# Attention groups written out instead of looped, softmax inverses by small DMAs, loads in five pieces, a new TensorE order

## What was changed

The 16 groups are written out, with constants in all waits. The four stages of `norm` on VectorE (transpose, reciprocal, copy, transpose) give way to a chain over the sync engine's queue: a DMA gathers four rows of 512 sums onto a 128 x 16 tile, VectorE inverts that, a DMA writes the inverses to DRAM, and another reads them back, each row to 32 partitions. The loads of the group after next come in five pieces, one at each score step, from the eighth step after a group's last block. The row stores of a block's maxima are four DMAs instead of eight. TENSOR_ORDER is another string with the same counts of letters, MAX_AHEAD is 87, and `evac` comes after the later of a block's last `V` and last `U`.

```diff
-NORM_STAGES = 4
 SHIFT_STAGES = 4
-SPLIT_STEPS = 2
+AFTER = {1: ("gather",), 3: ("invert",), 4: ("scatter", 0), 5: ("scatter", 1), 7: ("split",)}
+RELOAD_AT = max(AFTER) + 1
...
-MAX_AHEAD = 130
+MAX_AHEAD = 87
...
+        def end(group, qb):
+
+            ended[group, qb] += 1
+            if ended[group, qb] == 2:
+                put(group, "evac", qb)
+                norms.append([0, group, qb])
...
                     put(period, "tile", k // G)
+                    for s in norms:
+                        s[0] += 1
+                        if s[0] in AFTER:
+                            put(s[1], AFTER[s[0]][0], s[2], *AFTER[s[0]][1:])
+                        if s[0] >= RELOAD_AT and s[2] == NQB - 1:
+                            put(s[1], "reload", s[0] - RELOAD_AT)
+                    norms = [s for s in norms if s[0] < RELOAD_AT + NQB]
...
-        def over_groups(eng, body):
-
-            body(At(eng, None, -1), [s for s in sched if s[0] == 1])
-            body(At(eng, None, 0), [s for s in sched if s[0] >= 0])
-            with eng.Fori(0, NGROUP // B - 1) as i:
-                for k in range(1, B + 1):
-                    body(At(eng, i, k), sched)
-            body(At(eng, None, NGROUP - 1), [s for s in sched if s[0] <= 0])
-            body(At(eng, None, NGROUP), [s for s in sched if s[0] == -1])
+        def over_groups(body):
+
+            for g in range(-1, NGROUP + 1):
+                body([(g + off, *item) for off, *item in sched if 0 <= g + off < NGROUP])
...
+                        for b in range(P // DH):
+                            dst = qs[g % B][KD:KS, qb, :, :].rearrange("r h (t b i) -> r b (h t) i", t=TT, b=P // DH)
+                            sp.dma_start(dst[:, b], mrows[b * DH:(b + 1) * DH, qb % 2, :]).then_inc(rows_in[qb], 16)
+                    if kind == "reload" and g + B < NGROUP:
+
+                        wait(sp, raw_done, (g + 1) * 2 * NQB)
+                        load(g + B, s[0])
+                    if kind == "gather":
+
+                        qb = s[0]
+                        wait(sp, raw_done, g * 2 * NQB + 2 * (qb + 1))
+                        wait(sp, inverted, g * NQB + qb)
+                        sp.dma_start(sums_in[:, :], sraw[0:P:DH, qb % 2, :]).then_inc(gathered, 16)
+                    if kind == "scatter" and s[1] == 0:
+                        qb = s[0]
+                        wait(sp, inverted, g * NQB + qb + 1)
+                        sp.dma_start(rsum_dram[qb % 2, :, :], rsum[:, :]).then_inc(rsum_out, 16)
+                    if kind == "scatter" and s[1] == 1:
+
+                        qb = s[0]
+                        wait(sp, rsum_out, 16 * (g * NQB + qb + 1))
+                        wait(sp, ctx_ready, 3 * (g * NQB + qb - 2) + 1)
+                        sp.dma_start(rden[:, qb % 2, :], rsum_rows[qb % 2]).then_inc(spread[qb % 2], 16)
...
+                    if kind == "invert":
+                        n = g * NQB + s[0]
+                        wait(dve, gathered, 16 * (n + 1))
+
+                        wait(dve, rsum_out, 16 * n)
+                        nc.vector.reciprocal(rsum[:, :], sums_in[:, :]).then_inc(inverted, 1)
```

More of the change, by code:

```diff
@@ L17 @@
+import collections
 from contextlib import ExitStack
@@ L655 @@
 LOWEST = -3.3e38
-MAX_AHEAD = 130
+MAX_AHEAD = 87
+VALUES_BEHIND, SUMS_BEHIND = 0, 0
 TENSOR_ORDER = """
[L658 to L662, removed]
+SMSMMMSMMSSMSMMSMSVSMSSUSSSMVSMSSMSSMVMSMSMSUMMSUSMVUMMSMSSMVSMSMMSVSMSMMSSMSUSMSMSMSVMSMMSSVSSM
+MSUMMSSMVSSSMUMSSMVSMSSMMVSMVSMSUSMMSUUMMSMSSMVSMMSVMSSMMSVMSSMSMMVMSMSMSVMMSSMMSUSMMSVSSSMUMSSM
+MUSSMMMUSSVMSMSSVSSMSMVSSSMMMSSUMSSSMVSSMMMVSSMSUMSMSMSVUUMMSSMSMVMSMMSSMVMSUMMMSSSVMSMSMSUSMMMS
+SMSMVSMSSVMSMUMSMMVMSSUMMSVMMSSMSMVMSSSMMVMMSMSSMVMSMSMSMSUSMSMMSVMSMSSVMMSVMSMVSMSMUSMMVSMUMUMU
+MVUM
 """
@@ L671, in group_schedule @@
     out = []
[L672 to L675, removed]
+    shifts, norms = [], []
+    ended = collections.Counter()
+    for period in range(4):
+        at = {"S": 0, "M": MAX_AHEAD, "V": -VALUES_BEHIND, "U": -SUMS_BEHIND}
+        keep = period == 3
         def put(group, *item):
@@ L686, in group_schedule @@
                 if k % G == G - 1:
[L687 to L691, removed]
-                    put(period, "tile", k // G)
+                    put(period, "tile", k // G)
+                    for s in norms:
[5 more added lines that the diff above has]
+                    norms = [s for s in norms if s[0] < RELOAD_AT + NQB]
             if x == "M":
@@ L702, in group_schedule @@
                     shifts.append([1, group, MAXIMA[j][0]])
[L703 to L709, removed]
-            if x == "V":
-                put(period, "values", k)
-            if x == "U":
[L713 to L717, removed]
+            if x == "V":
+                group, step = period + k // n_v, k % n_v
+                put(group, "values", step)
+                qb, kt = STEPS[step]
+                if kt == TT * (qb + 1) - 1:
+                    end(group, qb)
+            if x == "U":
+                group, n = period + k // n_u, k % n_u
+                put(group, "sum", n)
+                qb = UNITS[n][0]
+                if n == n_u - 1 or UNITS[n + 1][0] != qb:
+                    end(group, qb)
     return out
@@ L727, in phase_b @@
     LOADS = 3 * NQB + 3 + 1
+    rsum_dram = nc.dram_tensor("sum_inverses", [2, P, G * TB // P], F32, kind="Internal").ap()
+    rsum_rows = [rsum_dram[s].rearrange("(h j) i -> h (j i)", h=G).unsqueeze(1).broadcast_to([G, DH, TB]) for s in range(2)]
     KD = 3 * DH
@@ L746, in phase_b @@
         sraw = sb("sraw", [P, 2, TB], F32)
-        sums_t = sb("sums_t", [P, TB // DH, DH], F32)
-        rsum = sb("rsum", [P, TB // DH], F32)
+        sums_in = sb("sums_in", [P, G * TB // P], F32)
+        rsum = sb("rsum", [P, G * TB // P], F32)
         rden = sb("rden", [P, 2, TB], F32)
@@ L761, in phase_b @@
         values_done, tile_added, sums_done = sem("values_done"), sem("tile_added"), sem("sums_done")
-        raw_done, norm_done, ctx_ready = sem("raw_done"), sem("norm_done"), sem("ctx_ready")
+        raw_done, inverted, ctx_ready = sem("raw_done"), sem("inverted"), sem("ctx_ready")
+        gathered, rsum_out = sem("gathered"), sem("rsum_out")
+        spread = [sem(f"spread{s}") for s in range(2)]
         ctx_stored = [sem(f"ctx_stored{s}") for s in range(2)]
@@ L767, in phase_b @@
         mx_ring = Ring(M_BANKS, B * N_M)
[L769 to L799, removed]
@@ L816, in ring_at, with load @@
-        def ring_at(at, off, n, j):
-            return (n if at.parity(off) == 0 else 0) + j
+        def over_groups(body):
+            for g in range(-1, NGROUP + 1):
+                body([(g + off, *item) for off, *item in sched if 0 <= g + off < NGROUP])
         N_SHIFT = NQB * SHIFT_STAGES
-        N_NORM = NQB * NORM_STAGES
         @block.sync
         def _(sp):
-            def load(g, u):
+            def load(g, piece):
+                u, head = g % B, g // B
                 tok = slice(u * T, (u + 1) * T)
-                for part, row in ((0, 0), (0, DH), (1, 2 * DH)):
-                    for qb in range(NQB):
-                        col = slice(u * T + qb * TB, u * T + (qb + 1) * TB)
+                if piece == 0:
+                    for part, row in ((0, 0), (1, DH), (0, 2 * DH)):
+                        sp.dma_start(ks[u][row:row + DH, :], k_dram[head, :, part, tok]).then_inc(group_in[u], 16)
+                    sp.dma_start(vs[u][:, :, :], v_dram[head, :, u * NKT:(u + 1) * NKT, :]).then_inc(group_in[u], 16)
+                else:
+                    qb = piece - 1
+                    col = slice(u * T + qb * TB, u * T + (qb + 1) * TB)
+                    for part, row in ((0, 0), (0, DH), (1, 2 * DH)):
@@ L831, in load @@
                         sp.dma_start(qs[u][row:row + DH, qb, :, :],
-                                     q_dram[g, :, part, col].rearrange("(h d) t -> d h t", h=G)
+                                     q_dram[head, :, part, col].rearrange("(h d) t -> d h t", h=G)
                                      ).then_inc(group_in[u], 16)
-                for part, row in ((0, 0), (1, DH), (0, 2 * DH)):
-                    sp.dma_start(ks[u][row:row + DH, :], k_dram[g, :, part, tok]).then_inc(group_in[u], 16)
@@ L836, in load, with body @@
-                sp.dma_start(vs[u][:, :, :], v_dram[g, :, u * NKT:(u + 1) * NKT, :]).then_inc(group_in[u], 16)
-            for u in range(B):
-                load(0, u)
+            for g in range(B):
+                for piece in range(1 + NQB):
+                    load(g, piece)
             sp.dma_start(c["w_out"][:, :, :, :], wo_pairs).then_inc(wo_in, 16)
-            def body(at, items):
-                for off, kind, *s in items:
-                    u = at.parity(off)
+            def body(items):
+                for g, kind, *s in items:
@@ L845, in body @@
                     if kind == "shift" and s[1] == SHIFT_STAGES - 1:
```

(109 more changed lines are left out.)

48 lines of the change are left out of this document (5 added, 43 removed).

## The program it belongs to

```python
xn = _layernorm(x, axis=-1)                      # x: 2 x 2048 x 1024, float32
s = _L0_attn_ref(xn, Wq, Wk, Wv, Wo)             # 32 query heads, 8 key/value heads of 32, causal
g = _silu(_L0_ffn_ref(xn, qw, sw, bias))
x = x + s * g
...
# within _L0_attn_ref, after rotary embedding of q and k:
scores = jnp.einsum('bhgtd,bhkd->bhgtk', qg, k) / math.sqrt(DH)
scores = jnp.where(causal[None, None, None], scores, jnp.finfo(jnp.float32).min)
attn = jax.nn.softmax(scores, axis=-1)
ctx = jnp.einsum('bhgtk,bhkd->bhgtd', attn, v)
return out @ Wo.T
```

## Where the time went without the edit

| | |
|---|---|
| median of 3 runs | 3289.66 us (3288.32 to 3292.44) |
| the profiled execution | 3294.13 us, span 3292.4 us |
| TensorE (PE) busy | 3009.7 us, 91% |
| VectorE (DVE) busy | 2364.4 us, 72% |
| ScalarE (ACT) busy | 1714.5 us, 52% |
| GpSimd (POOL) busy | 1411.8 us, 43% |

### Profiler output for the unedited kernel

The page is one execution under the profiler, slowest core; times in us unless marked ns, Lnnn a source line. Parts: engine busy times, 40 slices in busy tenths (PEclk is TensorE's granted clock), DMA queues, the critical chain, the costliest instruction groups (busy, mean ns, idle before and its releaser), DMA issues. The chain is left out here.

```text
span 3292.4 us, 100163 instructions
## 1 busy us (share of the span) xinstructions
PE 3009.7 (91%) x35168; PEld 1387.5 (42%) x35168; DVE 2364.4 (72%) x5513; ACT 1714.5 (52%) x3028; POOL 1411.8 (43%) x1307
## 2 busy tenths in 40 slices
PE   4499999999979999999999999999999999969999
PEld 4254544445432344444344444444444434324444
DVE  8657655676539989988888888888898898602222
ACT  3221222212212787787687787777778778750000
POOL 1010011100111767676676686676676667650000
PEclk6699999999986999999999999999999999989999
DMA  5212222122150011011011011101101101025553
GB/s 230 80 60 67 88 83 84 52 81 87 58 146 4 12 40 40 10 40 40 10 43 40 23 27 40 37 13 40 40 10 40 40 9 43 12 85 201 201 201 135
DMA packets 171641, 213.30 MB, mean 65 GB/s; under 512 B 60160, under 2 KB 137984, under 8 KB 170880
## 3 DMA queue, kind: packets, MB, share of 16 engines
q1 hardware_dynamic: 166528, 189.87, 19.0%
q10 hardware_dynamic: 4608, 16.78, 1.4%
HBM read 126.35 MB, written 79.69 MB: 63 GB/s over the span
## 5 line engine op out<-in xcount | busy, mean ns | idle before, releaser
L954 ACT ACTIVATE prob<-p_sc,exp_scale 128x512 f32<-128x512 f32 (+3 forms) x2560 | 1421.8, 631 | 456.3 <-PE p_sc L1073 435.3
L910 POOL TENSOR_TENSOR psum<-prob 128x512 f32<-128x512 f32 x768 | 964.7, 1290 | 201.0 <-ACT prob L954 200.9
L985 DVE TENSOR_REDUCE mpart<-p_max 128x1 f32<-128x512 f32 x1536 | 965.3, 678 | 108.4 <-PE p_max L1057 104.2
L1057 PE MATMUL p_max<-ks,qs 96*32 96x512 f16 (+3 forms) x10240 | 876.1, 365 | 85.7 <-DVE mpart L985 51.0
L1073 PE MATMUL p_sc<-qs,ks 98*32 98x512 f16 (+3 forms) x10240 | 820.8, 354 | 23.8 <-issue 18.6
L1087 PE MATMUL p_val<-prob,vs 128*32 128x512 f32 (+3 forms) x5120 | 592.5, 537 | 5.7 <-POOL prob L890 3.8
L989 DVE CUSTOM_DVE_ANT_0 p_max<-p_max,future 128x128 f32<-128x128 f32 (+3 forms) x1024 | 486.3, 509 | 89.1 <-PE p_max L1057 61.4
L1057 PEld LDWEIGHTS p_max<-ks,qs 96*32 96x32 f16 x10240 | 281.9, 96 | 587.4 <-DVE mpart L985 258.5
L1073 PEld LDWEIGHTS p_sc<-qs,ks 98*32 98x32 f16 x10240 | 283.9, 96 | 432.3 <-ACT prob L954 249.3
L402 POOL TENSOR_TENSOR z<-z,bias 128x512 f32<-128x512 f32 x64 | 83.5, 1305 | 795.0 <-ACT z L553 795.0
L583 PE MATMUL acc<-xt,w_qkv 128*128 128x512 f16 x1920 | 420.5, 381 | 1.9 <-ACT xt L513 1.2
(11 more groups left out here) (88 smaller groups left out, 1998.7 us busy)
## 6 DMA issues: line engine op xcount, KB each, us to landing
qs<-q_pairs SPq DMA_DIRECT2D x192, 128.0 KB, 3.6
xin<-in_x SPq DMA_DIRECT2D x32, 512.0 KB, 4.8
q_pairs<-pair SPq DMA_DIRECT2D x64, 256.0 KB, 2.6
gate<-gout SPq DMA_DIRECT2D x64, 256.0 KB, 2.0
context_pairs<-cpair SPq DMA_DIRECT2D x64, 256.0 KB, 2.7
cx<-context_pairs SPq DMA_DIRECT2D x16, 1024.0 KB, 9.2
x_again<-in_x SPq DMA_DIRECT2D x32, 512.0 KB, 4.7
gin<-gate SPq DMA_DIRECT2D x32, 512.0 KB, 5.5
```

What stands on the lines that cost most here:

```text
L910: nc.gpsimd.tensor_tensor(total, prob[:, (step - 1) % P_GEN, h, :] if begins else total, prob[:, slot, h, :], ALU.add).then_inc(tile_added, 1)
L954: nc.scalar.activation(prob[:, step % P_GEN, h, o:TB], bank[:, o:TB], ACT.Exp, scale=c["exp_scale"][:, 0:1]).then_inc(exp_done, 1)
L985: nc.vector.reduce_max(into, bank[:, 0:TB], AX.X).then_inc(max_taken, 1)
L1057: ins = nc.tensor.matmul(out[w:w + DH, 0:width], qs[u][0:KD, qb, h, t * P + w:t * P + w + DH], ks[u][0:KD, cb * TB:cb * TB + width], start ...
```

## Expected

TensorE was taken to bound the attention phase. Savings of 18.6 + 40 + 11 + 13 less 4 gave 79 us, taken as 74, for a forecast of 3216 us, range 3170 to 3268 us.

## Timing with the edit

Change in run time: +0.44%.

The changed kernel takes 3305.13 us (median of 6 runs, 3302.69 to 3308.5) against 3289.91 us before: a ratio of 1.0044, 95% interval 1.0031 to 1.0057. It is slower by 0.4%, where 2% faster was forecast. The profiled execution has a span of 3306.2 us.

The account below looks back on a forecast made before the run.

Parts of the forecast that it names:

- The step that failed: Attention phase: small DMAs land in about 1.7 us each, two score steps (about 2.8 us each) between them, no new stall.
- the strongest way to slower: Sums late behind reloads and row stores; VectorE's reciprocal waits 2 us in 64 blocks; about 3340 us; chance of slower 0.09.
- the loop's issue waits: Attention phase: TensorE's seven waits at trips of the loop over groups go away, saving 18.6 us.
- the waits for maxima: Attention phase: with VectorE relieved and the new order, 40 of TensorE's 48.3 us of waits for VectorE's maxima go.
- a shorter start and the clock: Start with 43 maxima less ahead: about 11 us; clock's 3% loss falling by a third: some 13 us.
- 4 us at the phase's end: End of attention phase: the last group pays some 4 us for the small DMAs, subtracted from the gain.
- the 93 us written: Attention phase: TensorE's idle time over nine 200 us stretches, put at about 93 us.

## Afterwards

### Why the prediction was wrong

**The main cause.** The change puts DMAs into the path of GpSimd: the inverses of a block's sums go from VectorE to DRAM and back by one queue. For the first block of each group the five load pieces of the group after next fall into the same place of that queue. In the group looked at, the write of the inverses is issued 4.4 us after the reciprocal, behind six loads; it lands 3.8 us later, and the read back takes another 6.0 us until GpSimd has the inverses, for which it has then waited 6.6 us. Its additions come late and in one run of 19.8 us; VectorE's scaling of 16 maxima, which begins in that run, is held until its end (8.6 to 11.4 us in 14 groups against a median of 0.21 us), the three PSUM banks of maxima are not emptied, and TensorE stands for 7.8 us, with the granted clock at 0.57 in the 10 us behind it. That makes 114 us of waits in the phase, where it was 6 us. With nothing but the loads moved from the 8th to the 12th score step the kernel took 3163.07 us instead of 3305.13 us: the place of the loads in the queue cost 142 us and turned a gain of 4% into a loss of 0.4%.

**The step that failed** said that small DMAs land in about 1.7 us each, have two score steps between them where VectorE waits, and so make no new stall. It looked only at what VectorE waits for, and put the way of the inverses to GpSimd at nothing. On that way two things were larger. The time before the issue was left out: the queue works in order, and each of the loads ahead takes it 0.4 to 0.7 us, 4.4 us for the six. And the landing of 1.7 us held for the write of the inverses in most blocks (a median of 1.5 us) but not behind the loads (3.8 us), and not for the read back of 256 KB, which was with GpSimd some 6 us after its issue. From the reciprocal to GpSimd's multiplication it was 14.2 us behind the loads; with the loads out of the way 7.7 us, and GpSimd did not wait there.

**The way to slower was looked for at the wrong engine.** The prediction named lateness behind the loads as the strongest way to slower, but put it on VectorE's reciprocal, 2 us in each of 64 blocks. VectorE's wait for the gathered sums was 32 us in all from 1140 to 2700 us, and no less (35 us) in the kernel with the later loads that was 4% faster. It was the other end of the chain, GpSimd, mostly in one block of four, and the loss came by way of an instruction that the diff does not touch.

**An engine off the path passed it on.** GpSimd was busy for only 137 of 200 us before, so a wait of 6.6 us there seemed free. It was not, twice over. With a pause on GpSimd that let the scaling through, the scalings took 276 ns on average and the wait for masked maxima 5.3 us, but the kernel still took 3279.64 us: TensorE now waited 82.7 us for the sums that GpSimd had not added yet, in part because of the pause itself (20.6 us). And with the multiplication by the inverses two score steps later, GpSimd's wait fell to 35.5 us, but 12 additions still ran late and in one piece, scalings of up to 9.0 us remained, and the kernel took 3256.37 us. Of the changed kernel and its variants, only the one with its additions on time had neither wait.

**What was right, and what was sized wrong.** The forecast added up 18.6 us for the loop's issue waits, 40 us for the waits for maxima and 24 us for a shorter start and the clock, less 4 us at the phase's end. The seven issue waits are gone. The wait for plain maxima fell by 28 us, not 40 (48.3 to 19.9 us, and to 20.8 us with the later loads). At the end of the phase a wait of 24.6 us for the first context, 18.8 us before, costs 6 us where 4 were put down. The start is shorter: from the first matmul for maxima to the first for scores it is 47.6 us instead of 74.1 us, and from 1020 to 1040 us TensorE is at full flow and a clock of 0.85, where it was at 0.50. (Nine stretches with 10.6 us of idle time each make 95 us, not the 93 us written; the sum does not use it.)

With the loads out of the way the sum that was forecast as 79 us is 128 us (3291.23 us for the kernel before in that comparison against 3163.07 us; the profiled spans differ by 127.9 us), more than even the fast end of the range allowed. The spans say how: TensorE's busy time for the same 35,168 matmuls fell from 3009.7 to 2931.1 us, 79 us, and the other 49 us is idle time. So the 24 us for start and clock were too small for what happened to TensorE's busy time. But not all of the 79 us is start and clock: from 1140 to 2700 us, behind the start, the busy time for one matmul fell from 62.4 to 60.2 ns, 3.5%, while the granted clock only went from 0.98 to 0.99. The prediction had no term for the rest, and no run shows what it comes from.

**What stays open.** The kernel before has a scaling of 3.4 us too, in 15 groups, at the third block, and it ends with a run of 12 additions. A pause on GpSimd that was meant to free it waited for the last block's scaling instead and only made GpSimd late (3410.6 us), so what the 3.4 us cost was not found.

### What to carry to other kernels

When a short result moves from an engine to DMAs, count the time until its issue as well as its landing, each DMA at its own size: write down what the queue issues between the links of the chain, for each place in the period, the rarest included, and put large loads behind the last link. When an engine that is not the bound gets a new wait, ask what it does after it: a late run of work reaches the engines that it holds up or that wait for its output. And if a line that the change does not touch doubles its busy time, look at its single longest instances and at what the neighbour engine did from their start to their end.

### What the runs showed of the hardware

VectorE's scaling (one operand, 128 x 16, float32 to float16, both in SBUF) did not wait for one instruction of GpSimd but for a whole run: 10.57 us, through eight additions of 1.24 us (19.83 us for 16) and the select behind them. GpSimd made those additions late and without a wait between them. In the kernel before it was the same on a smaller scale, 3.44 us to the end of a run of 12. In the kernel with the later loads, where GpSimd waited for ScalarE ahead of every four additions, the scaling was done in 1.07 us, with the end of the one addition that was under way, though three more followed that without a visible gap. Nor does every late run hold it: with the multiplication two score steps later, two groups of 16 had a scaling of 0.9 and 1.0 us in a run like those that held it for 9 us in others. What lets it through in the one case and not in the other the traces do not show, and it was not tried. With the scaling moved to ScalarE, the subtraction with two operands in SBUF was held in its place for up to 7.62 us. In the changed kernel VectorE's masked maxima, with one operand in PSUM, and its 128 x 16 reciprocal (239 to 255 ns) were not held.

The Trainium skill's page "SBUF — State Buffer", section "Who interferes with whom", says that `tensor_scalar` can enter a mode that takes the port pair which VectorE shares with GpSimd, that an instruction with two SBUF inputs contends with one of GpSimd that reads SBUF, and that of two that want the pair the first to issue has it for its whole instruction and the other blocks. The traces agree on which instructions are held; on how long they differ in the runs that held it, where it was not the instruction in flight (1.24 us) but the run; the 1.07 us of the kernel with the later loads is as the page has it.
